# Two shifted-window blocks around two dynamic convolutions: q and a third of k from one matmul, k rows placed by DMA

**Profiler page.** One profiled execution on the slowest core, in us unless ns is written; L12 is line 12 of the kernel. 1 busy time (PEld: TensorE's weight loads), 2 busy tenths in 40 slices (PEclk: granted clock), 3 DMA queues, 4 the chain that ended last, 5 costly groups with the idle time before them and its releaser, 6 DMA issues.

```text
span 470.6 us, 15721 instructions; the slowest of 8 cores (468.6 to 470.6 us)
## 1 busy us (share of the span) xinstructions
PE 445.8 (95%) x6459; PEld 315.7 (67%) x6459; DVE 355.3 (75%) x1254; ACT 311.1 (66%) x540; POOL 286.6 (61%) x413
## 2 busy tenths in 40 slices
PE   6789999999999999899999988999999999999996
PEld 4366777676777676554253456888777888877874
DVE  7878777977788976423736999888888888888762
ACT  1367778787768777563352457777777777777771
POOL 5568688855657442145095469777777777766331
PEclk9999999999999999999999999999999999999999
DMA  6414700000000000044061000000000000000000
GB/s 132 144 14 108 163 8 1 3 2 3 1 3 3 1 3 1 2 102 114 10 170 39 1 3 1 16 15 16 14 15 16 14 16 15 16 14 17 14 14 26
DMA packets 15322, 14.93 MB, mean 32 GB/s; under 512 B 10160, under 2 KB 14036, under 8 KB 14932
## 3 DMA queue, kind: packets, MB, share of 16 engines
q1 hardware_dynamic: 11884, 11.08, 9.4%
q0 software_dynamic: 1536, 2.50, 2.1%
q10 hardware_dynamic: 1832, 0.37, 0.5%
HBM read 6.38 MB, written 2.41 MB: 19 GB/s over the span
## 4 chain that ended last, share of the span: by engine, by line
PE 73%; DVE 11%; POOL 5%; SPq 4%; issue 3%; DMA 2%; ACT 2%; POOLq 0%; ACTq 0%; DVEq 0%
PE bank L570 14%; PE bank L580 11%; PE bank L523 7%; PE bank L513 6%; PE bank L426 6%; PE bank L500 5%; PE bank L544 4%; PE bank L488 4%; PE bank L478 4%; SPq L1496 4%; PE bank L471 4%; PE bank L1597 3%; PE bank L535 2%; DMA first_x_all<-x 2%; POOL last_rstd L779 1%
## 5 line engine op out<-in xcount | busy, mean ns | idle before, releaser
L787 POOL TENSOR_TENSOR first_prob<-first_prob,first_row_max 128x512 f32<-128x512 f32 (+1 forms) x39 | 38.6, 992 | 36.6 <-DVE first_row_max L941 36.3
L787 POOL TENSOR_TENSOR last_prob<-last_prob,last_row_max 128x392 f32<-128x392 f32 x48 | 40.6, 850 | 22.3 <-DVE last_row_max L941 22.3
L779 POOL TENSOR_TENSOR last_rstd<-last_moments,minus_half 98x8 f32<-98x8 f32 (+1 forms) x19 | 27.7, 1456 | 36.9 <-DVE last_moments L887 36.9
L779 POOL TENSOR_TENSOR first_rstd<-first_moments,minus_half 128x8 f32<-128x8 f32 (+2 forms) x17 | 22.2, 1308 | 33.8 <-DVE first_moments L887 33.8
L570 PE MATMUL bank<-last_xn_t,last_w 128*128 128x392 f32 x96 | 41.0, 516 | 1.2 <-ACT last_xn_t L680 1.2
L810 POOL TENSOR_SCALAR last_xn<-last_x_all,last_moments,last_rstd 98x96 f32<-98x96 f32 x56 | 39.8, 718 | 1.5
L1706 POOL DMA_DIRECT2D conv_down<-conv_front x48 | 23.8, 504 | 26.6 <-ACT conv_front L1217 26.3
L570 PE MATMUL bank<-first_xn_t,first_w 128*128 128x512 f32 (+1 forms) x78 | 38.7, 586 | 1.1 <-ACT first_xn_t L680 0.7
L580 PE MATMUL bank<-last_w,last_hid_t 128*98 128x96 f32 x384 | 36.9, 253 | 0.0
L580 PEld LDWEIGHTS bank<-last_w,last_hid_t 128*98 128x98 f32 x384 | 34.6, 167 | 1.8 <-issue 0.2
L680 ACT ACTIVATE last_prob_t<-bank 128x392 f32<-128x392 f32 x48 | 22.2, 503 | 19.5 <-PE bank L513 19.5
(11 more groups left out here) (227 smaller groups left out, 1161.3 us busy)
## 6 DMA issues: line engine op xcount, KB each, us to landing
conv_down<-conv_front SPq DMA_DIRECT2D x48, 50.8 KB, 2.4
conv_down<-conv_front POOLq DMA_DIRECT2D x48, 50.8 KB, 2.2
conv_w_hyper<-L_Wh SPq DMA_DIRECT2D x2, 1188.0 KB, 11.3
y<-last_y SPq DMA_DIRECT2D x16, 147.0 KB
first_x_all<-x SPq DMA_DIRECT2D x1, 1392.0 KB, 7.8
first_x_all<-x SPq DMA_DIRECT2D x1, 768.0 KB, 7.8
first_w<-L_w ACTq DMA_DIRECT2D x2, 144.0 KB
last_w<-L_w SPq DMA_DIRECT2D x2, 144.0 KB
```

Source lines behind the costliest of these rows:

```text
L779: last = pool.tensor_tensor(rstd[:, norms, 0:n], moments[:, 5, norms, 0:n], minus_half[0:TOKENS, norms, 0:n], ALU.pow)
L787: pool.tensor_tensor(logits, logits, row_max[:, s, 0:2 * n].unsqueeze(2).to_broadcast([P, 2 * n, N]), ALU.subtract).then_inc(sub_done, 1)
```

**Timings so far.**

| | before |
|---|---|
| median of 3 runs (us) | 474.87 |
| lowest, highest (us) | 472.95, 496.62 |
| span of the profiled execution (us) | 470.6 |
| TensorE matmuls busy | 445.8 us, 95% |
| VectorE busy | 355.3 us, 75% |
| ScalarE busy | 311.1 us, 66% |
| GpSimd busy | 286.6 us, 61% |
| TensorE's share of the chain that ended last | 73% |

**Task.**

```python
qkv = xw @ qkv_w + qkv_b                                   # xw: normalised windows, 96 channels
qkv = qkv.reshape(Bn, N, 3, HEADS, HEAD_DIM).transpose(2, 0, 3, 1, 4)   # 6 heads of 16
q, k, v = (qkv[0], qkv[1], qkv[2])
attn = jnp.einsum('bhnd,bhmd->bhnm', q * HEAD_DIM ** -0.5, k)
attn = softmax(attn + bias + mask)
out = jnp.einsum('bhnm,bhmd->bhnd', attn, v).reshape(Bn, N, DIM) @ proj_w + proj_b
x1 = x + merge(out)
return x1 + gelu(_ln(x1, norm2_gamma, norm2_beta) @ mlp_w1 + mlp_b1) @ mlp_w2 + mlp_b2
```

**Change tried.** In all quads but the first of each block, one matmul of 128 output rows gives q (96 rows) and the first third of k (32 rows); the other 64 rows of k come from two matmuls that take half the tokens each and write to PSUM rows 0 to 63 and 64 to 127. Query and key now both stand right behind the projection (query first). The columns of the q and k weights are reordered so that the two heads of a pair alternate row by row; ScalarE copies each result once, and four DMAs on the SyncE queue write the even rows into the one copy of k and the odd rows into the other. The loads of later weights are spread over the steps on that queue. The transpose of a finished y moves from the step's start to before the projection, the placing of y on VectorE moves ahead of the norms, the statistics of norm 1 are taken earlier in a place of their own, the roots of the two norms are two operations with a semaphore each, and the division by the sums is one operation in place of one per window.

```diff
+def in_heads(columns):
+    return columns.rearrange("p (s e d) -> p s e d", e=2, d=HEAD_DIM)
+
+def alternating(columns):
+    return columns.rearrange("p (s d e) -> p s e d", e=2, d=HEAD_DIM)
...
-        self.q_t = sb("q_t", [C, TILES, 2, SLOT])
+        self.q_t = sb("q_t", [P, TILES, 2, SLOT])
+        self.k_raw = k_raw[:, 0:TILES * 2 * N].rearrange("p (t b n) -> p t b n", t=TILES, b=2)
...
-    v_bank, k_bank, q_bank, xn1_bank = banks[0], banks[2], banks[3], banks[7]
+    v_bank, xn1_bank = banks[0], banks[7]
+    k_bank, q_bank = banks[3], banks[2]
...
+    def token_halves(n):
+        return [(slice(SLOT * h, SLOT * (h + 1)), slice(2 * h, min(2 * h + 2, n))) for h in range(2) if 2 * h < n]
...
+        def place_first_pair(j):
+            n = shape.tiles(j)
+            sp.wait_ge(q_copied, j + 1)
+            for e in range(2):
+                sp.dma_start(k_t[e:2 * HEAD_DIM:2, e, 0:n], q_t[C + e:P:2, 0:n, :, 0:N]).then_inc(k_placed, DMA)
+
+        def place_other_pairs(j):
+            n = shape.tiles(j)
+            sp.wait_ge(k_copied, j + 1)
+            for e in range(2):
+                sp.dma_start(k_t[2 * HEAD_DIM + e:C:2, e, 0:n], k_raw[e:SLOT:2, 0:n]).then_inc(k_placed, DMA)
...
+        def step(k):
+            if 0 < k + 1 < QUADS:
+                place_first_pair(k + 1)
+                place_other_pairs(k + 1)
+            if not from_image:
+                later.load(sp, k)
+            if 0 <= k - 2 < QUADS and not to_image:
+                store_y(k - 2)
...
+            for rows, tiles in token_halves(n):
+                last = pe.matmul(k_bank[rows, 0:(tiles.stop - tiles.start) * TOKENS], wqkv[:, P:2 * C],
+                                 xn1_t[:, tiles, :, 0:N], start=True, stop=True)
+            last.then_inc(k_done, 1)
+
+        def query(j):
+            n = shape.tiles(j)
+            pe.wait_ge(xn1_t_copied, j + 1)
+            bank_free(q_bank, j)
+            rows = C if j == 0 else P
+            pe.matmul(by_token(q_bank, n)[0:rows], wqkv[:, 0:rows], xn1_t[:, 0:n, :, 0:N],
+                      start=True, stop=True).then_inc(q_done, 1)
...
             pe.wait_ge(q_copied, j + 1)
             pe.wait_ge(k_copied, j + 1)
+            if j > 0:
+                pe.wait_ge(k_placed, 4 * DMA * j)
...
-            if placed and to_image and k <= QUADS:
-                take_y(k - 3)
+            if after and k >= 0:
+                query(k + 1)
             if after:
                 key(k + 1)
                 value(k + 1)
...
-            if after:
+            if after and k < 0:
                 query(k + 1)
...
+            if here and to_image and k > 1:
+                take_y(k - 2)
             if here:
                 project(k)
...
-            for e in range(2):
-                last = act.activation(k_t[0:C, e, 0:n], by_token(k_bank, n)[0:C], ACT.Copy,
-                                      scale=head_mask[:, e:e + 1])
+            for rows, tiles in token_halves(n):
+                wide = tiles.stop - tiles.start
+                last = copy(k_raw[:, tiles], by_token(k_bank, wide)[rows])
             last.then_inc(k_copied, 1)
...
-        def inverse_roots(k):
+        def inverse_root(k, norm, j):
+            n = shape.tiles(j)
             pool.wait_ge(var_done, k + 3)
-            for norms, n in norms_in_one(k):
-                last = pool.tensor_tensor(rstd[:, norms, 0:n], moments[:, 5, norms, 0:n],
-                                          minus_half[0:TOKENS, norms, 0:n], ALU.pow)
-            last.then_inc(rstd_done, 1)
+            pool.tensor_tensor(rstd[:, norm, 0:n], moments[:, 5, norm, 0:n], minus_half[0:TOKENS, norm, 0:n], ALU.pow
+                               ).then_inc(rstd_done[norm], 1)
...
-            for t in range(n):
-                last = dve.tensor_tensor(att[:, t, :].rearrange("p (h d) -> p h d", h=HEADS),
-                                         out_ps[:, t, :, 0:HEAD_DIM],
-                                         inv_sum[:, t, :].unsqueeze(2).to_broadcast([P, HEADS, HEAD_DIM]), ALU.mult)
-            last.then_inc(att_done, 1)
+            dve.tensor_tensor(att[:, 0:n, :].rearrange("p t (h d) -> p (t h) d", h=HEADS),
+                              out_ps[:, 0:n, :, 0:HEAD_DIM].rearrange("p t h d -> p (t h) d"),
+                              inv_sum[:, 0:n, :].rearrange("p t h -> p (t h)").unsqueeze(2)
+                              .to_broadcast([P, n * HEADS, HEAD_DIM]), ALU.mult).then_inc(att_done, 1)
```

More of the change, by code:

```diff
@@ L88, in __init__ @@
         self.minus_half = ctx.enter_context(nc.sbuf_tensor("minus_half", [P, 2, TILES], F32))
+        self.q_scale = ctx.enter_context(nc.sbuf_tensor("q_scale", [P, 1], F32))
+        self.parity = ctx.enter_context(nc.sbuf_tensor("parity", [P, 2], F32))
+        self.parity_done = nc.alloc_semaphore("parity_done")
         self.cleared = nc.alloc_semaphore("ident_cleared")
@@ L97, in make, with scale_query, mark_parity @@
         pool.memset(self.ones[:, :], 1.0).then_inc(self.cleared, 1)
+    def scale_query(self, dve):
+        dve.memset(self.q_scale[0:C, :], HEAD_DIM ** -0.5)
+        dve.memset(self.q_scale[C:P, :], 1.0)
+    def mark_parity(self, dve):
+        dve.wait_ge(self.cleared, 2)
+        dve.tensor_reduce(self.parity[...], self.ident[:, :].rearrange("p (m e) -> p e m", e=2), AX.X, ALU.add
+                          ).then_inc(self.parity_done, 1)
+def in_heads(columns):
+    return columns.rearrange("p (s e d) -> p s e d", e=2, d=HEAD_DIM)
+def alternating(columns):
+    return columns.rearrange("p (s d e) -> p s e d", e=2, d=HEAD_DIM)
 class SwinWeights:
@@ L111, in sem @@
             return nc.alloc_semaphore(f"{name}_{label}")
-        self.head_mask = sb("head_mask", [C, 2])
         self.wqkv = sb("wqkv", [P, 3 * C])
@@ L121, in __init__ @@
         self.bias_in = sb("bias_in", [C + 1, HIDDEN + 3 * C])
+        self.wqkv_raw = self.bias_in[0:C, HIDDEN:HIDDEN + 3 * C]
         self.table = sb("table", [window, HEADS, 2 * window - 1, window])
@@ L134, in __init__ @@
         self.qkv_parts = [
-            (self.wqkv[0:C, :], w["qkv_w"]), (self.beta_row[:, 0, C:C + 1], w["beta1"]),
+            (self.wqkv_raw, w["qkv_w"]), (self.beta_row[:, 0, C:C + 1], w["beta1"]),
             (self.bias_in[C:C + 1, HIDDEN:], w["qkv_b"]), (self.gamma[:, 0:1], w["gamma1"]),
@@ L138, in __init__ @@
         self.parts = [
-            (self.head_mask[:, :], w["head_mask"]), (self.w1[0:C, :], w["w1"]),
+            (self.w1[0:C, :], w["w1"]),
             (self.bias_in[C:C + 1, 0:HIDDEN], w["b1"]), (self.beta_row[:, 1, C:C + 1], w["beta2"]),
@@ L188, in fold_beta1 @@
         pe.wait_ge(self.qkv_loaded, DMA * len(self.qkv_parts))
-        pe.matmul(bank1[0:C + 1, 0:3 * C], self.beta_row[:, 0, :], self.wqkv[0:C, :], start=True, stop=True
+        pe.matmul(bank1[0:C + 1, 0:3 * C], self.beta_row[:, 0, :], self.wqkv_raw, start=True, stop=True
                   ).then_inc(self.beta1_done, 1)
@@ L208, in fold1 @@
         dve.wait_ge(self.beta1_done, 1)
-        dve.tensor_tensor(self.wqkv[C:C + 1, :], bank1[C:C + 1, 0:3 * C], self.bias_in[C:C + 1, HIDDEN:], ALU.add)
-        dve.tensor_scalar(self.wqkv[0:C, :], self.wqkv[0:C, :], self.gamma[:, 0:1], None, ALU.mult
+        dve.tensor_tensor(alternating(self.wqkv[C:C + 1, 0:2 * C]), in_heads(bank1[C:C + 1, 0:2 * C]),
+                          in_heads(self.bias_in[C:C + 1, HIDDEN:HIDDEN + 2 * C]), ALU.add)
+        dve.tensor_tensor(self.wqkv[C:C + 1, 2 * C:], bank1[C:C + 1, 2 * C:3 * C], self.bias_in[C:C + 1, HIDDEN + 2 * C:],
+                          ALU.add)
+        dve.tensor_scalar(alternating(self.wqkv[0:C, 0:2 * C]), in_heads(self.wqkv_raw[:, 0:2 * C]), self.gamma[:, 0:1],
+                          None, ALU.mult)
+        dve.tensor_scalar(self.wqkv[0:C, 2 * C:], self.wqkv_raw[:, 2 * C:], self.gamma[:, 0:1], None, ALU.mult
                           ).then_inc(self.folded, 1)
@@ L249, with __init__ @@
 class SwinBuffers:
-    def __init__(self, nc, ctx, name, shape, from_image):
+    def __init__(self, nc, ctx, name, shape, from_image, k_raw):
         def sb(label, dims):
@@ L304, in swin_block @@
     wqkv, wproj, w1, w2, b2 = weights.wqkv, weights.wproj, weights.w1, weights.w2, weights.b2
-    rel, head_mask = weights.rel, weights.head_mask
+    rel = weights.rel
     N, QUADS = shape.tokens, shape.quads
@@ L326, in swin_block @@
     xn2, xn1_t, xn2_t, att_t, q_t = buffers.xn2, buffers.xn1_t, buffers.xn2_t, buffers.att_t, buffers.q_t
-    k_t, v_pair, prob, row_max, prob_t = buffers.k_t, buffers.v_pair, buffers.prob, buffers.row_max, buffers.prob_t
+    k_raw, k_t, v_pair, prob, row_max, prob_t = buffers.k_raw, buffers.k_t, buffers.v_pair, buffers.prob, buffers.row_max, buffers.prob_t
     inv_sum, att, hid_t = buffers.inv_sum, buffers.att, buffers.hid_t
     pads_done = buffers.pads_done
-    v_bank, k_bank, q_bank, xn1_bank = banks[0], banks[2], banks[3], banks[7]
+    v_bank, xn1_bank = banks[0], banks[7]
```

(159 more changed lines are left out.)

**Predicted.** TensorE alone was taken to bound both window blocks. Key's overlapping halves save about 10 us, starting up and large loads cost a microsecond or two, split roots give some back: 465.5 us, with 458 to 476 holding 8 times in 10.

**After the run.** New time over old: 1.0347, so slower.

The changed kernel is slower: 489.8 us median against 473.4 us, a ratio of 1.0347 (95% interval 1.0322 to 1.0373). All medians here leave out single slow runs, over 20 us above the others (496.6 and 513.6 us of the kernel before, 528.9 and 536.2 us in two of the experiments). The profiled execution has a span of 487.3 us, 16.7 us more than before.

What follows compares the result with a forecast made beforehand.

Steps and rivals of the forecast that it cites:

- 10 us less matmul time: Key in both blocks: 0.33 us less in 15 quads and 0.43 us in 12, if its halves overlap.
- may cost a microsecond or two: Starting up and large weight loads sharing the queue with the placing: a microsecond or two lost.
- VectorE stays off the chain: Both blocks' steps: ScalarE, VectorE and GpSimd change by some tenths of a microsecond per step, off the chain.
- key takes half: Key's two half-token matmuls overlap in separate PSUM halves, from 0.66 us (last block) and 0.86 us (first).
- the trip of k fits into the step: Last block, query's end to scores: 6.8 us hold exp, copies and four issues (3 us) and a 2.4 us landing.
- The estimated slack of 1.4 us: Time left between k's landing and the scores in a last-block step: about 1.4 us, an estimate.
- The prediction's rival, late placing for 487 us: Scores wait 0.8 us in each of 27 quads: 22 us lost against 10 gained; slower by over 2%: chance 0.12.

Runs made afterwards that it cites:

- both edits: Changed kernel with loads later and thin, and y finished behind norm 2 in the last block: 470.45 us, ratio 0.9924 to the kernel before.
- the loads later and thin: Changed kernel with last block's loads one step later, convolutions' loads over steps 1 to 10, large ones at 12: 475.47 us, ratio 1.004.

**Why the prediction was wrong.**

It forecast 465.5 us, with 10 us less matmul time; measured were 489.8 us, 3.5% slower.

**The main cause of the loss is the order of work on the SyncE queue in the first block.** The placements of k, which every next group of scores now needs, share one in-order queue with the loads of later weights. SyncE stood 10.1 us at a load that waits for GpSimd's clearing, with quad 2's placement behind it. With the last block's loads issued one step later and nothing else changed, the kernel took 478.7 us and not 489.8; with the convolutions' loads spread as well it took 475.5 us. So 14.3 us, most of the 16.4 us lost (489.8 against 473.4 us), hang on that queue.

**The step that failed** is the sentence of the prediction that starting up and the large loads on the placing's queue "may cost a microsecond or two". Quad 6 was 15.0 us late. The step weighed how long the transfers move, and left out that a queue stops at a wait: the loads' wait for GpSimd was in the code that the diff moves. The large loads alone, which the step did name, were also more than it allowed: with the other loads out of the way, quad 6's placement landed after 6.46 us behind them, where such a placement lands in 2.0 us (median of the page), and spreading the loads gave 3.2 us more. The Trainium skill, "DMA: Bandwidth & Descriptors", section "Queues, rings and completion order", says that on each DMA engine the descriptors of a queue are consumed in ring order; the 6.46 us agree with that.

**That VectorE stays off the chain** failed in the last block. Query used to stand between the transposes of the probabilities, and its 0.66 us covered the time in which VectorE finished y (0.56 us) and normalised (0.99 us). With query moved away, TensorE reached norm 2's transposes before VectorE was done, and the step stayed at 12.00 us. Between the MLP's product and these transposes TensorE had 2.16 us of work before and 1.50 us after. With the two VectorE operations exchanged, the step was 11.65 us and the kernel 5.0 us faster (484.8 us). The matmul time was saved in every step, and spent again on this short wait and on the transposes behind it, which took 0.54 us and not 0.34.

**That key takes half**, as its two halves were to overlap, was right in kind and too large. Two half-sized matmuls took 0.48 us in place of 0.66 in the last block and 0.58 in place of 0.86 in the first: 0.18 and 0.28 us saved, not 0.33 and 0.43. Value's matmuls, now behind matmuls of 64 rows, fell from 0.81 to 0.66 us in both blocks, which was not foreseen; query rose from 0.66 to 0.69 us in the last block and from 0.86 to 1.05 us in the first, where the transposes of y fell by 0.13 us and those of norm 2 rose by 0.08. Together these rows give 0.30 and 0.29 us a step, and without the waits a step was 0.31 us shorter in the last block (11.96 to 11.65) and 0.28 in the first (14.01 to 13.73). Over 15 and 12 steps that is 8 us, where 10 were forecast.

**That the trip of k fits into the step** (copy, four issues, landing) held in the steady steps. In one of the last block the last placement is issued by 314.68 us, lands some 1.9 us later, and the scores start at 317.30. The estimated slack of 1.4 us was 0.7 us: from the end of query to the last issue it took 4.1 us and not 3, and the landing 1.9 us and not 2.4. At the start of the last block it did not fit: in the changed kernel the scores of quad 2 waited 0.7 us for their placement. The prediction's rival, late placing for 487 us, was the right suspect in the wrong form: not 0.8 us in each of 27 quads, but the early quads of the first block. That its 487 us lie near the measured 489.8 is chance.

With the loads spread and the two VectorE operations exchanged, the kernel took 470.45 us, 0.5 to 1.0% under the kernel before, some 3 us, where the steps save 8. Part of the rest is lost at the start of each block, and not to the placing. From the scores of quad 0 to those of quad 1 it is 13.76 us in place of 11.91 in the first block, and 10.50 in place of 8.27 in the last, 4.1 us in all. Of query, key and value for quad 1, key came first before and query comes first now. Their rows for the first block and for the last (start, us, engine and line, out<-in, and in brackets the wait ahead), from the kernel before and then from the one with both edits:

```profile
21.18 1.07 PE L471 MATMUL bank<-first_xn_t,first_wqkv 128*96 128x512 f32 x2 [2.07 <-DVE first_prob L935]
273.26 0.87 PE L471 MATMUL bank<-last_xn_t,last_wqkv 128*96 128x392 f32 x2 [1.11 <-DVE last_prob L935]
```

```profile
22.92 2.05 PE L549 MATMUL bank<-first_xn_t,first_wqkv 128*128 128x512 f32 x2 [2.83 <-DVE first_prob L1036]
273.19 0.90 PE L549 MATMUL bank<-last_xn_t,last_wqkv 128*128 128x392 f32 x2 [1.83 <-DVE last_prob L1036]
```

Both wait until VectorE has read quad 0's scores out of the PSUM bank that they write, and VectorE reads them later now, since the statistics of norm 1 (0.74 us), which the change takes earlier, stand ahead. The granted clock is lower there too: 0.78 against 0.89 from 16.5 to 32 us, and 0.86 against 1.00 from 269 to 281 us. This is read from the traces; no run moved the statistics back.

**What to carry to other kernels.**

When a transfer becomes part of the inner loop, look at everything else on its queue: what waits there, and for whom, counts as much as how many bytes move. A matmul that is moved away was also a filler; look at which engine worked in its shadow, and whether what follows is ready without it. And read a step's saving from scores to scores, not from the moved instruction: here 0.30 us less matmul work gave nothing until two VectorE operations changed places.

**What the runs showed of the hardware.**

An early wait costs more than its length, since TensorE's granted clock falls behind it: quad 2's scores came 9.55 us late in the changed kernel, quad 3's 11.70 us. One line each for the same stretch, from the changed kernel and from the one with the loads later and thin (stretch, its length, TensorE busy, granted clock, DMA share, GB/s; the changed kernel first, with the stretch ahead of it):

```profile
30.00:47.00 17.00, 9.85 (x174) 0.92 0.09 14
47.00:56.00 9.00, 6.54 (x61) 0.58 0.22 45
```

```profile
47.00:56.00 9.00, 9.00 (x183) 1.00 0.12 28
```

Behind a stretch in which its TensorE was busy 9.85 of 17 us, the changed kernel runs at 0.58 of the full clock on average (full is 2.4 GHz, the other level 1.2 GHz), and a group of scores takes 2.00 us where it takes 1.04 to 1.05 us at 1.00.

A matmul took longer right behind matmuls with another number of output rows. In the first block of the kernel before, key (96 output rows) took 1.03 us right behind the projection, whose matmuls there have 64 rows (at 45.49 us), and 0.86 us behind the transposes of y with 96 rows (at 60.23 us). Those transposes took 0.57 us right behind the projection, where transposes of the same size took 0.44 us elsewhere in the step. In the changed kernel query took 1.05 us right behind the projection. The values, with 64 rows, took 0.81 us behind a full key before the change and 0.66 us behind its two halves of 64 rows. The Trainium skill, "TensorEngine Tiling (Array Packing)", section "Key Properties", states that a change of the tiling mode drains the engine; these 0.13 to 0.19 us agree with it, though no run here changed the order of the shapes alone.

An issue of a placement took SyncE about 0.6 us, so that four took 2.4 us of the trip, more than the 1.9 to 2.0 us from an issue to its landing (medians of part 6 of the page).
